# Attention with decayed scores on one core: the transposition of the row maxima as a single-pass product, one products-block earlier

### What is the reference?

```python
q, k, v = proj(Wq, bq), proj(Wk, bk), proj(Wv, bv)         # [1, 16, 2048, 8]
attn_scores = einsum('bhqd,bhkd->bhqk', q, k) / sqrt(D)
decay_mask = einsum('hnqk,hn->hqk', dp ** abs(t_q - t_k), softmax(mix))   # two decays a head
attn_probs = softmax(attn_scores * decay_mask[None], axis=-1)
out = einsum('bhqk,bhkd->bhqd', attn_probs, v)
x = x + out.reshape(S, 128) @ Wo.T + bo
...
x = x + ffn(layernorm(x))                                  # router, 8 experts, gates
```

### What does the change do?

The maxima are turned by a matmul against a unit matrix held in fp32r, a copy of ident that VectorE makes once before the steps, where a transposition against the fp32 unit matrix stood; the operands are now both fp32r. It is issued at the end of step 4n-4, behind the last B product of the step and ahead of the value products, where it stood at the start of step 4n-3 behind them. Its slot of the ring stays behind the four B products of step 4n-4, with only the rarer products of step 4n-3 now behind it. ScalarE's copy moves likewise: right behind the fourth Exp of step 4n-4, ahead of the small work that may follow there and of the copy of PV. SyncE starts the four DMAs at step 4n-3 of its own program instead of 4n-2.

```diff
--- before.py
+++ after.py
@@ -63,8 +63,8 @@
 
 def nm_at(t):
 
-    n = (t + 3) // 4
-    return n if (t + 3) % 4 == 0 and 0 <= n < H * NB else None
+    n = (t + 4) // 4
+    return n if (t + 4) % 4 == 0 and 0 <= n < H * NB else None
 
 
 def base_at(t):
@@ -94,9 +94,10 @@
     begin, scores, n = {}, {}, EARLY_BASES
     for t in range(FIRST_STEP, LAST_STEP):
         begin[t] = n
-        n += sum(f(t) is not None for f in (nm_at, base_at, sum_at, last_sum_at))
+        n += sum(f(t) is not None for f in (base_at, sum_at, last_sum_at))
         scores[t] = n
         n += BT if 0 <= t < STEPS else 0
+        n += nm_at(t) is not None
     begin[LAST_STEP] = n
     return begin, scores
 
@@ -105,17 +106,17 @@
 
 
 def ring_of_nm(n):
-    return RING[BT * n - 3]
+    return SCORES[BT * n - 4] + (BT if n >= 1 else 0)
 
 
 def ring_of_base(k):
     t = T * k - 36
-    return k if k < EARLY_BASES else RING[t] + (nm_at(t) is not None)
+    return k if k < EARLY_BASES else RING[t]
 
 
 def ring_of_sum(k):
     t = T * k + 18
-    return RING[t] + (nm_at(t) is not None) + (base_at(t) is not None)
+    return RING[t] + (base_at(t) is not None)
 
 
 def ring_of_last_sum(i):
@@ -138,6 +139,7 @@
         oT = sb("oT", [P, S])
         xT = sb("xT", [P, S])
         ident = sb("ident", [P, P])
+        identr = sb("identr", [P, P], F32R)
         groups = sb("groups", [P, D + 1])
         cols = sb("cols", [P, 8])
         wqk = sb("wqk", [P, H, 2 * ROWS])
@@ -224,6 +226,7 @@
         transposed = sem("transposed")
         xT_ready = sem("xT_ready")
         v_made, v_ready = sem("v_made"), sem("v_ready")
+        identr_made = sem("identr_made")
         small, small_act, tables = sem("small"), sem("small_act"), sem("tables")
         wqk_ready = sem("wqk_ready")
 
@@ -419,7 +422,7 @@
                         if k >= 2:
                             sp.wait_ge(b_made, SCORES[T * (k - 1) - 1] + BT)
                         keys(sp, k, at - 4, gk[k % 2])
-                n, at = divmod(t + 2, BT)
+                n, at = divmod(t + 3, BT)
                 if at == 0 and 0 <= n < H * NB:
                     maxima_rows(n)
                 k, at = divmod(t - 19, T)
@@ -664,6 +667,14 @@
                 factor(1, v)
             powers(1)
 
+            def maxima_out(n):
+                e = ring_of_nm(n)
+                if n >= 1:
+                    k, i = divmod(n - 1, NB)
+                    act.wait_ge(shifted[i], 16 * LV * (k + 1))
+                act.wait_ge(b_made, e + 1)
+                act.activation(nmT[:], B[e % BRING][0:2 * BT, 0:P], ACT.Copy).then_inc(b_used, 1)
+
             def last_sums_out(i):
                 rows = slice(32 * i, 32 * i + D + 1)
                 e = ring_of_last_sum(i)
@@ -689,13 +700,6 @@
                     if n >= NB:
                         act.wait_ge(b_made, ring_of_sum(n // NB - 1) + 1)
                     act.activation(pvs[:, n % NB, :], PV[:, :], ACT.Copy).then_inc(pv_out, 1)
-                if nm_at(t) is not None:
-                    e = ring_of_nm(nm_at(t))
-                    if nm_at(t) >= 1:
-                        n, i = divmod(nm_at(t) - 1, NB)
-                        act.wait_ge(shifted[i], 16 * LV * (n + 1))
-                    act.wait_ge(b_made, e + 1)
-                    act.activation(nmT[:], B[e % BRING][0:2 * BT, 0:P], ACT.Copy).then_inc(b_used, 1)
                 if base_at(t) is not None:
                     projections(base_at(t))
                 if sum_at(t) is not None:
@@ -715,6 +719,8 @@
                         act.activation(probs[:, (BT * t + c) % PROBS, :], B[e % BRING][:, :], ACT.Exp)\
                             .then_inc(b_used, 1)
                     if c == 3:
+                        if nm_at(t) is not None:
+                            maxima_out(nm_at(t))
                         k, at = divmod(t + 35, T)
                         if 2 <= k < H:
                             if at < LV:
@@ -913,17 +919,10 @@
                 mm.then_inc(rt_made, 1)
 
             pe.wait_ge(v_ready, NB)
+            pe.wait_ge(identr_made, 1)
             for t in range(FIRST_STEP, LAST_STEP):
                 k, q = divmod(t, T)
                 i, r = divmod(q, BT)
-                if nm_at(t) is not None:
-                    n = nm_at(t)
-                    e = ring_of_nm(n)
-                    pe.wait_ge(nm_split, 3 * n + 2)
-                    if e >= BRING:
-                        pe.wait_ge(b_used, e - BRING + 1)
-                    pe.transpose(B[e % BRING][0:2 * BT, 0:P], nmp[:, n % 2].rearrange("p a t -> p (a t)"), ident[:])\
-                        .then_inc(b_made, 1)
                 if base_at(t) is not None:
                     base_product(base_at(t))
                 if last_sum_at(t) is not None:
@@ -966,6 +965,15 @@
                     turned(t, r, half_of(i))
                     around(t, k, i, r)
                     b_product(b_bank(SCORES[t] + 3)[:, :], k, i, r, second, 0, 0, QB).then_inc(b_made, 1)
+                if nm_at(t) is not None:
+
+                    n = nm_at(t)
+                    e = ring_of_nm(n)
+                    pe.wait_ge(nm_split, 3 * n + 2)
+                    if e >= BRING:
+                        pe.wait_ge(b_used, e - BRING + 1)
+                    pe.matmul(B[e % BRING][0:2 * BT, 0:P], nmp[:, n % 2].rearrange("p a t -> p (a t)").bitcast(F32R),
+                              identr[:], start=True, stop=True, skip_group_check=True).then_inc(b_made, 1)
                 if 0 <= t - 1 < STEPS:
                     accumulate(t - 1)
 
@@ -1117,6 +1125,9 @@
                     ins = dve.tensor_tensor(vals[:, BT * g + t, :, :].rearrange("p h d -> p (h d)"),
                                             quarter[g][:, P * t:P * (t + 1)], bvo[:, 0, :], ALU.add)
                 ins.then_inc(v_ready, 1)
+            dve.wait_ge(in_c, 16 * 3)
+            dve.tensor_copy(identr[:], ident[:]).then_inc(identr_made, 1)
+
             def maxima_first(m):
                 n, r = divmod(m, BT)
                 dve.wait_ge(a_made, 2 * m + 1)
```

### Where does the old version spend its time?

One profiled execution on the slowest core, in us unless ns is written; L12 is line 12 of the kernel. 1 busy time (PEld: TensorE's weight loads), 2 busy tenths in 40 slices (PEclk: granted clock), 3 DMA queues, 4 the chain that ended last, 5 costly groups with the idle time before them and its releaser, 6 DMA issues.

```text
span 1023.7 us, 19139 instructions
## 1 busy us (share of the span) xinstructions
PE 956.5 (93%) x6650; PEld 529.4 (52%) x6650; DVE 826.6 (81%) x1495; ACT 830.0 (81%) x1590; POOL 414.9 (41%) x569
## 2 busy tenths in 40 slices
PE   3479999999999999999999999999999999998998
PEld 1244444444444444444444444445444467786886
DVE  5387888888888888888888888889898567888875
ACT  5327989898888988898888988898787678888896
POOL 0363544444444544444444544444117312423222
PEclk9768999999999999999999999999999899999999
DMA  3763536352634526352635526355630020403050
GB/s 98 132 119 60 106 63 129 64 103 61 121 67 95 105 57 131 68 104 60 121 65 98 104 59 131 67 105 137 126 126 16 13 75 20 83 1 104 11 93 11
DMA packets 34656, 84.70 MB, mean 83 GB/s; under 512 B 10512, under 2 KB 19600, under 8 KB 28160
## 3 DMA queue, kind: packets, MB, share of 16 engines
q1 hardware_dynamic: 33112, 81.04, 38.3%
q10 hardware_dynamic: 1448, 2.45, 1.1%
HBM read 15.98 MB, written 1.11 MB: 17 GB/s over the span
## 4 chain that ended last, share of the span: by engine, by line
PE 67%; ACT 20%; DVE 4%; issue 4%; ACTq 2%; DMA 1%; POOL 1%; SPq 0%; POOLq 0%; DVEq 0%
PE PV L867 19%; PE B L834 16%; ACT probs L715 13%; PE A L801 10%; PE B L845 3%; ACT parts L605 3%; PE A L973 2%; PE A L974 2%; PE A L975 2%; PE B L975 2%; PE B L973 2%; PE B L974 2%; PE B L772 1%; PE B L942 1%; ACT usum L706 1%
## 5 line engine op out<-in xcount | busy, mean ns | idle before, releaser
L715 ACT ACTIVATE probs<-B 128x512 f32<-128x512 f32 x1024 | 533.4, 598 | 77.0 <-PE B L834 76.4
L1123 DVE TENSOR_REDUCE mx<-A 128x1 f32<-128x1024 f32 x256 | 313.5, 1225 | 120.6 <-PE A L801 119.0
L834 PE MATMUL B<-stageQ,stageK 50*128 50x512 f32 (+2 forms) x1280 | 371.3, 398 | 1.6 <-ACT probs L715 0.7
L801 PE MATMUL A<-stageK,stageQ 48*128 48x512 f32 (+2 forms) x1536 | 315.1, 381 | 6.0 <-DVE mx L1135 3.0
L834 PEld LDWEIGHTS B<-stageQ,stageK 50*128 50x128 f32 x1280 | 190.6, 193 | 172.9 <-ACT probs L715 108.9
L867 PE MATMUL PV<-probs,vh 128*32 128x512 f32 x2048 | 276.9, 613 | 0.0
L1130 DVE TENSOR_REDUCE mx<-A 128x1 f32<-128x896 f32 x256 | 276.6, 1081 | 0.0
L801 PEld LDWEIGHTS A<-stageK,stageQ 48*128 48x128 f32 x1536 | 191.3, 192 | 30.2 <-DVE mx L1135 6.6
L510 POOL CAST nmp<-nm 128x4 fp32r<-128x4 f32 x64 | 14.8, 232 | 329.4 <-DVE nm L1142 329.4
L845 PE MATMUL B<-ident,dm 64*128 64x64 f32 x512 | 122.2, 239 | 15.4 <-ACT nmT L698 9.9
L739 ACT ACTIVATE hH_t<-A,b1v 128x512 fp32r<-128x512 f32 x128 | 88.1, 688 | 22.9 <-PE B L975 12.6
(11 more groups left out here) (155 smaller groups left out, 969.6 us busy)
## 6 DMA issues: line engine op xcount, KB each, us to landing
stageK<-parts SPq DMA_DIRECT2D x62, 320.0 KB, 4.7
stageQ<-parts SPq DMA_DIRECT2D x63, 256.0 KB, 3.5
stageK<-parts SPq DMA_DIRECT2D x62, 160.0 KB, 5.7
stageQ<-parts SPq DMA_DIRECT2D x63, 128.0 KB, 3.5
stageQ<-nmT SPq DMA_DIRECT2D x256, 4.0 KB
parts<-in_w SPq DMA_DIRECT2D x2, 2048.0 KB, 9.5
stageQ<-parts SPq DMA_DIRECT2D x63, 64.0 KB, 3.1
gates_a<-scratch SPq DMA_DIRECT2D x2, 1536.0 KB, 14.4
```

The source lines that it names most:

```text
L715: act.activation(probs[:, (BT * t + c) % PROBS, :], B[e % BRING][:, :], ACT.Exp)\
L801: return pe.matmul(out_, query_rows(k, i, v, DOT, P * r, P), key_rows(k, j, v, DOT, c0, cn), start=True, stop=True, skip_group_check=True)
L834: return pe.matmul(out_, key_rows(k, j, v, SHIFTED, P * r, P), query_rows(k, i, v, SHIFTED, c0, cn), start=True, stop=True, skip_group_che ...
L1123: dve.tensor_reduce(mx[:, n % 2, r, 0:1], A[0][:, :], AX.X, ALU.max).then_inc(a_free, 1)
```

### What were the times without the change?

| what | before |
|---|---|
| time, median of 3 runs | 1026.64 us (1025.38 to 1027.23) |
| the profiled execution: time, span | 1025.57 us, 1023.7 us |
| granted TensorE clock, mean | 0.973 |
| PE busy | 956.5 us (93%) |
| ACT busy | 830.0 us (81%) |
| DVE busy | 826.6 us (81%) |
| POOL busy | 414.9 us (41%) |
| chain that ended last | PE 67%, ACT 20%, DVE 4% |

### Did it help?

Change in run time: +1.2%.

| what | before | after |
|---|---|---|
| time, median | 1026.01 us (4 runs, 1021.17 to 1027.23) | 1037.67 us (4 runs, 1034.94 to 1040.21) |
| ratio, 95% interval | | 1.0122 (1.008 to 1.0165) |
| span of the profiled execution | 1023.7 us | 1033.1 us |
| granted TensorE clock, mean | 0.973 | 0.974 |
| waits of PE for nmT's copy / for nmT's DMAs | 9.9 us / 0.4 us | none listed / 4.6 us |

The change made the kernel 1.2% slower, with the clock as it was. The page of the changed kernel: busy time of the engines, and the chain that ended last.

A forecast was written before the change was run, and what follows sets the result against it. TensorE was taken to limit the attention steps. Saving 0.11 us 64 times, 7 us, plus 1 us from the earlier copy gave 1026.6 - 8 = 1018.6 us; predicted 1019.0 us, range 1013.5 to 1026.0.

The forecast's parts named there:

- The transposition holds TensorE for 0.21 us, 64 times: Attention steps with a transposition of the maxima: each is 0.21 us longer, so 64 x 0.21 = 13.4 us lie on the path.
- One pass is a quarter of it, 0.05 us: Product of the maxima on TensorE: one pass in place of several, put at a quarter, an estimate of 0.05 us.
- The wait for the second Exp comes out level and costs 0.05 us: Product's new place: second Exp ends about 423.20, value products start 423.24; 0.05 us allowed for semaphore and refilled pipeline.
- The operand is there: Product's input in the new place: GpSimd finishes it at 422.84, so no wait for it was counted.
- The wait for ScalarE's copy of the maxima, 9.9 us, mostly comes back as another wait; 1 us is gained: Next step's third B bank: earlier copy frees it, 9.9 us in 26 waits; most returns at the first Exp, 1 us counted.
- TensorE is the limit of an ordinary step: Attention steps: TensorE sets the 2.66 us of a step without a transposition, of which ScalarE's four Exps take 2.06 us.
- The strongest way to the other side: Value products stall at the second Exp: 0.25 us plus 0.05 against 0.21, 6 us lost, 1032.5 us; chance of slower 0.10.

### Why was the prediction wrong?

The forecast was a gain of about 8 us, to 1019 us; the kernel went from 1026.0 to 1037.7 us. The loss has two causes. A head of the attention is 16 steps, numbered 0 to 15 here; steps 0, 4, 8 and 12 hold the product of the maxima, and an ordinary step holds none. Steps 16 to 249 of the 256 took 11.4 us more in the changed kernel. With SyncE's order of DMAs put back 6.4 of these are gone and 5.0 stay. Against the forecast it is the other way round: of the 19 us between 1019 and 1037.7, some 6 are SyncE's, and some 13 are a gain of 8 on TensorE's side that was a loss of 5.

**The main cause of the loss: the DMAs of the maxima reach the query rows too late for step 8 of each head.** The change starts them one step earlier in SyncE's program. There they stand ahead of a pair of key DMAs that used to be issued before them. SyncE issues one DMA after the other without a gap in this stretch, 0.6 to 1.8 us each, so the pair, now behind the wait for the maxima, delays the stores of the sums, the query DMAs and the next maxima behind it: their last DMA was issued at 421.62 us instead of 418.62, 1.6 us later even against TensorE's later steps. Step 7, at whose end the wait stands, grew from 2.66 to 3.03 us on the mean, 5.5 us in sum. With only SyncE's order put back the kernel took 1031.2 us, the span fell by 5.9 us, and step 7 was 2.66 us again; with only SyncE's new order put into the kernel before, step 7 was 3.91 us and the kernel took 1061.4 us. The Trainium skill, page "Perfetto Trace Analysis", section "What 'DMA-bound' means", names this kind of limit: the issuing engine's track is solid with DMA slices, which are the making of descriptors and not the movement of data. The trace agrees that the track is solid: the maxima's DMAs carry 4 KB each and still take 0.61 us of SyncE apiece (median). The prediction gave the change of SyncE's place no term at all; that step was missing.

**The second cause: the product holds TensorE longer in the new place than the transposition did in the old.** Point by point:

- *The transposition holds TensorE for 0.21 us, 64 times.* Right for the old place: 0.205 us.
- *One pass is a quarter of it, 0.05 us.* Right for the pass, wrong as the price of the product. The pass costs 0.06 us (two products in a row made the step 0.059 us longer), but from the start of the product to the start of the value products 0.150 us pass, where the transposition has 0.200. In the old place with the format alone changed, 0.158 us remained of 0.205. The format is worth 0.05 us a time, not 0.15; alone it made no measurable difference in time (ratio 0.9989, 0.9949 to 1.0028). The page "Perfetto Trace Analysis" of the Trainium skill, section "Transposes", advises a transpose over a standard matmul for a logical transposition; here the fp32r matmul was 0.05 us shorter than the fp32 transposition in both places, and the measurement decides. The two differ in format as well, and no run compares them in one format.
- *The wait for the second Exp comes out level and costs 0.05 us.* Wrong, the largest mis-sized term on TensorE's side. The value products used to start 1.67 us into the step, and the product started at 1.825, in 61 of 63 such steps 0.143 to 0.145 us behind the end of the second Exp: 0.155 us of wait. Where a shorter first Exp let the second end early enough, such a step became 0.17 us shorter. The second Exp does end nearly level with the old start of the value products, at 1.68 us: a row of four Exps with 2.06 us is four instructions of about 0.6 us that overlap, one every 0.48 to 0.49 us, so the second ends 1.085 us after the first starts, not 1.03 as the prediction had it. What was too small is the allowance of 0.05 us for what comes behind it. TensorE takes the wait for the bank as an instruction of its own, which runs from 0.037 to 0.088 us behind the end of the Exp; the weight load starts at 0.113 and the product at 0.144. Wait and product make 0.305 us against 0.205 before, 64 x 0.10 = 6.4 us lost. With only the place changed (ScalarE's copy with it) and the fp32 transposition kept, the kernel took 1033.6 us (ratio 1.0070, 1.0036 to 1.0104), and such a step 3.017 us instead of 2.867.
- *The operand is there.* Right, by a full microsecond, but for the last product: it waits 2.1 us for GpSimd where the transposition waited 1.1, and its step grew from 4.32 to 6.19 us, of which this is 1.0.
- *The wait for ScalarE's copy of the maxima, 9.9 us, mostly comes back as another wait; 1 us is gained.* About right. That wait is gone from the list, the steps 13 and 1 became 0.10 us shorter, steps 5 and 9 became up to 0.04 us longer, and the steps behind the product sum to 1.5 us less.
- *TensorE is the limit of an ordinary step.* Wrong as a premise. When the first Exp of every even step was cut from 512 to 128 columns, which leaves out three quarters of its probabilities, steps without any product of the maxima fell from 2.67 to 2.35 us, just the 0.32 us by which that Exp became shorter, and the kernel took 1007.6 us. The step runs from the first B product through the first Exp to the fourth B product, which needs its bank, and on to the value products. "PE 93% busy" hid this, since the records of TensorE's products take in such waits: with the short Exp, PE was listed as busy for 927.6 us, and with the full one for 959.7 us, for the same products. It follows that anything put between the fourth B product and the value products lies on this path and is paid in full; the bank that it needs decides when it can start.
- *The strongest way to the other side: the wait stalls the value products, 0.30 us in all, and 6 us are lost.* This is what TensorE's side did, 0.305 us a time and 6.4 us, with a split of 0.155 and 0.150 us where the prediction had 0.25 and 0.05. It had been given too small a chance, and without SyncE's part it came out too low by half.

What stays open: how the 0.09 us around the product divide between the change of operands, the weight load of 8 columns and the pipeline, and whether the 0.144 us shrink when the wait for the bank is no instruction of its own. The wait itself is shown in two ways. The product starts 0.144 us behind the second Exp with the fp32r product and 0.145 with the fp32 transposition. And in steps 12, where the fourth B product starts at 1.49 us whether the first Exp is cut or not, the cut made the second Exp end 0.32 us sooner: the product then no longer waited and started 1.86 us into the step instead of 2.03, and the step shrank from 3.180 to 3.013 us. The kernel before has 3.080 us there, so without that wait the change would have gained 0.07 us a time on TensorE.

### What carries over to other kernels?

A diff that moves one instruction on TensorE can move its followers on other engines too, as it moved SyncE's DMAs here; for each engine that issues DMAs without a gap, list what now stands behind the moved wait, and price it by the time to issue. Before a price is given to a place on a busy engine, ask whether that engine or a loop through a shared ring of banks sets the step: shorten one link of the loop and see whether ordinary steps move. The tiny product between two batches cost more for its surroundings (0.09 us) than for its columns (0.06 us), so the cheaper format saved little (0.05 us), and the wait for its bank in the new place cost more than that (0.155 us).

### What did the runs show of the hardware?

A wait of TensorE can cost twice. In the kernel before with SyncE's new order alone, TensorE was idle for 1.49 us, and the granted clock then was 0.51 (1.2 GHz) for the stretch from 148.6 to 152 us in which it was fully busy; the mean clock of that execution was 0.950 instead of 0.973, and steps 8 to 10 of a head, behind the wait, grew by 0.25 to 0.54 us on the mean. In the changed kernel, where the waits in step 7 were shorter (its steps 7 last 3.03 us on the mean and not 3.91), the mean clock stayed at 0.974.

How soon TensorE goes on behind the ScalarE instruction that frees its bank differed between two products. The weight load of the fourth B product carries the wait itself and starts 0.051 us behind the end of the Exp in ordinary steps; the product of the maxima has the wait for the bank in an instruction of its own, and its weight load starts 0.113 us behind the Exp and the product 0.144 us. The fp32 transposition of a 128x8 operand lasts 0.273 us and the fp32r product 0.220 us by the trace, a difference of 0.053 us that agrees with the 0.05 us found in the steps.
